# A macaron layer on eight cores: block 0's down projection in f16 halves, and new orders ahead of the loop

## What was changed

Block 0 joins the blocks whose down projection runs in f16 halves; block 3 stays in f32. Its three hidden chunks get the steps HP0 0 to 2 on ScalarE and GpSimd. The steps ahead of the loop stand in a new order on all four engines; apart from the HP0 steps the lists hold the same steps.

```diff
-SPLIT = (1,2)
+SPLIT = (0,1,2)
...
 TENSOR_BEFORE = each(
-    "weights 0", "warm 0", "weights 1", "warm 1", "T0 0", "warm 2", "weights 2", "warm 3", "H0 0", "H0 1", "T0 1", "H0 2", "fqT 0", "biases 0", "H0 3",
-    "H0 4", "wvT 0", "T0 2", "H0 5", "D0 0", "H0 6", "H0 7", "T0 3", "H0 8", "fkT 0", "wvS 0", "D0 1", "H0 9",
-    "H0 10", "MH 0", "H0 11", "T1 0", "D0 2", "TQ 0", "V 0", "K 0", "qp 0", "D0 3", "MH 1", "T1 1", *maxima(0, 0, 2),
-    "T1 2", "K 1", *maxima(0, 2, 3), "MH 2", *maxima(0, 3, 4), "K 2", *maxima(0, 4, 6), "qp 3", *maxima(0, 6, 7),
-    "T1 3", *maxima(0, 7, 8), "V 2", *maxima(0, 8, 9), "qp 1", "K 3", "V 3", *maxima(0, 9, 11), "qp 7", "qp 4",
-    "qp 2", *maxima(0, 11, 12), "c 0", *maxima(0, 12, 13), "bout 0", *maxima(0, 13, 15), "fvT 0", *maxima(0, 15, 16),
-    "V 1", *maxima(1, 0, 1), "qp 6", *maxima(1, 1, 2), "G 0", "G 1", *maxima(1, 2, 3), "G 2", "G 3", "nm 0", "qp 5",
-    "scores 0", *maxima(1, 3, 6), "scores 1", *maxima(1, 6, 10))
+    "weights 0", "warm 0", "weights 1", "warm 1", "T0 0", "warm 2", "weights 2", "warm 3", "H0 0", "H0 1", "H0 2", "T0 1", "fqT 0", "T0 2", "fkT 0",
+    "biases 0", "H0 3", "H0 4", "H0 5", "wvT 0", "D0 0", "MH 1", "MH 2", "T0 3", "H0 6", "H0 7", "bout 0", "H0 8",
+    "H0 9", "H0 10", "D0 1", "MH 0", "T1 0", "H0 11", "TQ 0", "K 0", "fvT 0", "D0 2", "qp 0", "D0 3", "T1 1",
+    *maxima(0, 0, 2), "c 0", "wvS 0", "K 1", *maxima(0, 2, 3), "T1 2", "qp 1", *maxima(0, 3, 4), "K 2",
+    *maxima(0, 4, 5), "G 0", "G 1", *maxima(0, 5, 8), "qp 2", "T1 3", *maxima(0, 8, 9), "V 1", *maxima(0, 9, 11),
+    "K 3", "qp 4", *maxima(0, 11, 12), "qp 6", *maxima(0, 12, 14), "qp 7", *maxima(0, 14, 16), "qp 3", "G 2", "G 3",
+    *maxima(1, 0, 1), "qp 5", *maxima(1, 1, 2), "V 2", "nm 0", "V 0", "V 3", "scores 0", *maxima(1, 2, 5), "scores 1",
+    *maxima(1, 5, 10))
...
 VECTOR_BEFORE = each(
...
-    *maxima(0, 12, 16), *maxima(1, 0, 1), "V 1", "shift 0", *maxima(1, 2, 3), *maxima(1, 1, 2), "nm 0",
-    *maxima(1, 3, 7), "scores 0", *maxima(1, 7, 8), "scores 1", *maxima(1, 9, 10), *maxima(1, 8, 9))
...
+    *maxima(0, 11, 16), "shift 0", *maxima(1, 0, 2), "nm 0", "V 2", "V 0", "V 3", *maxima(1, 2, 6), "scores 0",
+    *maxima(1, 7, 8), *maxima(1, 6, 7), *maxima(1, 9, 10), "scores 1", *maxima(1, 8, 9))
 POOL_BEFORE = each(
-    "ln0 0", "ln0 1", "ln0 2", "ln0 3", "HP0 3", "HP0 4", "HP0 5", "HP0 6", "ln1 0", "HP0 7", "HP0 8", "ln1 1",
-    "ln1 2", "ln1 3", "bv_fo 0", "qp 2", "xb 0", "qp 3", "qp 4", "qp 6", "qp 5", "scores 0", "qp 7", "scores 1")
+    "ln0 0", "ln0 1", "ln0 2", "HP0 0", "ln0 3", "HP0 1", "HP0 2", "bv_fo 0", "HP0 3", "HP0 4", "HP0 5", "ln1 0",
+    "HP0 6", "HP0 7", "HP0 8", "ln1 1", "ln1 2", "ln1 3", "qp 7", "qp 6", "qp 3", "qp 2", "xb 0", "scores 0", "qp 4",
+    "scores 1", "qp 5")
```

More of the change, by code:

```diff
@@ L92 @@
-    "T1 3", *maxima(0, 7, 8), "V 2", *maxima(0, 8, 9), "qp 1", "K 3", "V 3", *maxima(0, 9, 11), "qp 7", "qp 4",
-    "qp 2", *maxima(0, 11, 12), "c 0", *maxima(0, 12, 13), "bout 0", *maxima(0, 13, 15), "fvT 0", *maxima(0, 15, 16),
-    "V 1", *maxima(1, 0, 1), "qp 6", *maxima(1, 1, 2), "G 0", "G 1", *maxima(1, 2, 3), "G 2", "G 3", "nm 0", "qp 5",
-    "scores 0", *maxima(1, 3, 6), "scores 1", *maxima(1, 6, 10))
-SCALAR_BEFORE = each(
[6 rows of a table removed]
-VECTOR_BEFORE = each(
[L104 to L107, removed]
-    *maxima(0, 12, 16), *maxima(1, 0, 1), "V 1", "shift 0", *maxima(1, 2, 3), *maxima(1, 1, 2), "nm 0",
-    *maxima(1, 3, 7), "scores 0", *maxima(1, 7, 8), "scores 1", *maxima(1, 9, 10), *maxima(1, 8, 9))
[3 rows of a table added]
@@ new lines @@
+VECTOR_BEFORE = each(
+    "ln0 0", "norm0 0", "ln0 1", "T0 0", "ln0 2", "H0 0", "norm0 1", "ln0 3", "H0 1", "H0 2", "T0 1", "biases 0",
+    "H0 3", "T0 2", "H0 4", "wvT 0", "D0 0", "ln1 0", "H0 5", "H0 6", "T0 3", "H0 7", "H0 8", "D0 1", "H0 9", "ln1 1",
+    "H0 10", "K 0", "H0 11", "D0 2", "ln1 2", "qp 0", "D0 3", "ln1 3", "c 0", *maxima(0, 1, 2), *maxima(0, 0, 1),
+    *maxima(0, 2, 3), "K 1", *maxima(0, 3, 4), "qp 1", *maxima(0, 4, 5), "K 2", *maxima(0, 5, 11), "V 1", "K 3",
+    *maxima(0, 11, 16), "shift 0", *maxima(1, 0, 2), "nm 0", "V 2", "V 0", "V 3", *maxima(1, 2, 6), "scores 0",
+    *maxima(1, 7, 8), *maxima(1, 6, 7), *maxima(1, 9, 10), "scores 1", *maxima(1, 8, 9))
```

## The program it belongs to

```python
x = L0_attn_z                                   # (1, 2048, 128)
x = x + 0.5 * ffn(layernorm(x))                 # the first FFN, hidden width 384
x = x + attention(layernorm(x))                 # 16 heads of width 64, over all 2048 tokens
x = x + 0.5 * ffn(layernorm(x))                 # the second FFN

def ffn(x):
    h = silu(einsum('bsd,hd->bsh', x, wg)) * einsum('bsd,hd->bsh', x, wu)
    return einsum('bsh,dh->bsd', h, wd)         # the down projection
```

## The kernel as it stood

| | before |
|---|---|
| median time of the runs | 245.87 us |
| time of the profiled execution | 245.54 us |
| its span | 243.7 us |
| TensorE busy | 233.4 us (96%) |
| ScalarE busy | 174.9 us (72%) |
| GpSimd busy | 166.3 us (68%) |
| VectorE busy | 157.8 us (65%) |
| share of TensorE in the chain that ended last | 86% |

### Profiler output for the unedited kernel

How to read it: one execution, slowest core, us unless ns; L and a number is a source line. 1 busy time by engine, 2 the same in 40 slices (tenths; PEclk the granted TensorE clock), 3 DMA queues, 4 the chain that set the end, 5 groups by cost and what they waited for, 6 DMA issues and landing times.

```text
span 243.7 us, 4407 instructions; the slowest of 8 cores (242.0 to 243.7 us)
## 1 busy us (share of the span) xinstructions
PE 233.4 (96%) x1579; PEld 153.0 (63%) x1579; DVE 157.8 (65%) x381; ACT 174.9 (72%) x250; POOL 166.3 (68%) x129
## 2 busy tenths in 40 slices
PE   7899999999899999999999999999999999999695
PEld 7779877586655556656555666655565664564494
DVE  1697858997787777566667756665775635434342
ACT  3488988878957786687588668758866788888301
POOL 6436943819797888687678868867886886776310
PEclk9999999999999999999999999999999999999889
DMA  5960001232100000000000000000000000000000
GB/s 146 221 140 4 1 3 43 65 88 46 24 0 0 3 0 0 3 1 0 0 3 0 0 5 0 0 3 1 0 3 1 0 3 1 3 3 0 0 3 23
DMA packets 6926, 5.11 MB, mean 21 GB/s; under 512 B 1127, under 2 KB 6456, under 8 KB 6904
## 3 DMA queue, kind: packets, MB, share of 16 engines
q1 hardware_dynamic: 5960, 4.24, 7.5%
q10 hardware_dynamic: 944, 0.59, 0.9%
HBM read 3.09 MB, written 0.13 MB: 13 GB/s over the span
## 4 chain that ended last, share of the span: by engine, by line
PE 86%; DVE 6%; DMA 3%; issue 2%; ACT 1%; POOL 1%; DVEq 0%; ACTq 0%; POOLq 0%
PE banks L921 14%; PE banks L1096 12%; PE banks L1097 12%; PE banks L1163 12%; PE banks L1142 9%; PE banks L913 5%; PE banks L984 3%; PE banks L902 3%; PE banks L1126 3%; DVE X L847 3%; PE banks L1173 2%; DMA X<-in_z 2%; PE banks L1008 2%; PE banks L1020 2%; PE banks L1036 1%
## 5 line engine op out<-in xcount | busy, mean ns | idle before, releaser
L482 POOL TENSOR_TENSOR Pl<-work,Ph 128x1024 f16<-128x1024 f32 (+1 forms) x64 | 127.3, 2005 | 34.6 <-ACT work L643 34.5
L756 DVE TENSOR_REDUCE pm<-banks 128x1 f32<-128x512 f32 x128 | 86.4, 689 | 32.2 <-PE banks L921 31.7
L638 ACT ACTIVATE Ph<-banks 128x1024 f16<-128x1024 f32 x64 | 65.9, 1030 | 40.1 <-PE banks L1097 40.1
L643 ACT ACTIVATE work<-banks 128x1024 f32<-128x1024 f32 x64 | 66.3, 1035 | 0.0
L921 PE MATMUL banks<-KK,QQ 128*128 128x512 f32 x128 | 61.5, 497 | 2.0 <-DVE X L847 1.2
L1096 PE MATMUL banks<-QQ,KK 128*128 128x512 f32 x128 | 51.4, 402 | 0.9 <-DVE QL L823 0.5
L1097 PE MATMUL banks<-QL,K 66*128 66x512 f32 x128 | 50.8, 397 | 0.0
L921 PEld LDWEIGHTS banks<-KK,QQ 128*128 128x128 f32 x128 | 23.6, 189 | 24.4 <-DVE pm L756 11.8
L1142 PE MATMUL banks<-Ph,TT 128*128 128x512 f16 x128 | 37.6, 383 | 0.5 <-ACT work L643 0.5
L1163 PE MATMUL banks<-Pl,TT 128*32 128x512 f16 x256 | 33.5, 382 | 0.6 <-POOL Pl L482 0.6
L1166 PE MATMUL banks<-Pl,ones 128*32 128x512 f16 x128 | 33.4, 382 | 0.0
(11 more groups left out here) (134 smaller groups left out, 283.3 us busy)
## 6 DMA issues: line engine op xcount, KB each, us to landing
X<-in_z SPq DMA_DIRECT2D x4, 256.0 KB, 7.1
QQ<-QQ SPq DMA_DIRECT2D x16, 64.0 KB, 2.0
fo_u<-in_fco_w SPq DMA_DIRECT2D x1, 512.0 KB
K<-KK SPq DMA_DIRECT2D x4, 128.0 KB, 2.3
fq<-in_fcq_w SPq DMA_DIRECT2D x1, 256.0 KB, 4.3
fk<-in_fck_w SPq DMA_DIRECT2D x1, 256.0 KB, 4.9
fv<-in_fcv_w SPq DMA_DIRECT2D x1, 256.0 KB, 5.6
w_int<-in_w_gate ACTq DMA_DIRECT2D x1, 192.0 KB, 4.8
```

The source lines that it names most:

```text
L482: nc.gpsimd.tensor_tensor(Pl[:, t % RING, part], Pf[:, t % 2, part], Ph[:, t % RING, part], ALU.subtract).then_inc(lo_ready, 1)
L638: nc.scalar.activation(Ph[:, t % RING, :].rearrange("p (k q) -> p k q", k=KPS), scores, ACT.Exp)
L643: nc.scalar.activation(Pf[:, t % 2, :].rearrange("p (k q) -> p k q", k=KPS), scores, ACT.Exp).then_inc(exp_done, 1)
L756: return nc.vector.reduce_max(pm[:, block_ % 2, tile, chunk:chunk + 1], full, AXX)
```

## Measured

Change in run time: +2.4%.

The changed kernel takes 251.56 us (median of four runs, 250.68 to 252.14) against 245.88 us before: 1.0237 times as long, 95% interval 1.0207 to 1.0267. The profiled execution takes 252.14 us with a span of 250.3 us on its slowest core, core 2. One of the four runs, 251.86 us, counts as slow (one die over 1% longer than the other, at a lower clock) and is left out of the ratio.

What follows compares the result with a forecast made beforehand. TensorE was taken to set the time ahead of the loop and in it. Gains of 1.23 and 0.54 us, together 1.8, less 0.5 and 0.3 us, net about 1.0 us: 244.8 us forecast, range 243.7 to 246.0.

Steps and rivals of the forecast that it cites:

- the saving on TensorE: Ahead of the loop: block 0's down projection falls from 2.68 us in f32 to 1.45 in f16 halves, 1.23 us off TensorE.
- the covered wait: Ahead of the first scores: two value projections of 0.84 us each cover TensorE's 0.54 us wait for VectorE's shift rows.
- 0.5 us of stalls of TensorE ahead of the loop: Charge for three more ScalarE copies, three GpSimd subtractions and hidden chunk 9 held longer on VectorE: 0.5 us.
- 0.3 us for more work of VectorE at the loop's start: Charge for three value corrections and one more maximum following the shift copy on VectorE: 0.3 us.
- The way to slower: Ahead of the loop: late ScalarE copies and VectorE's backlog, 2.5 us of stalls outrun the gain, 246.6 us; slower: chance 0.13.
- what is gained or lost ahead of the loop arrives at the end undiminished: TensorE leads in the loop too, so any gain or loss ahead of it should reach the total time in full.

## Review

### Why the prediction was wrong

**The main cause: the new orders.** With the new orders alone, block 0 still in f32, the kernel took 251.79 us, 1.023 (1.0203 to 1.0256) times the kernel before; the whole change took 251.56 us, 1.0237 times. They lengthen the stage ahead of the loop over scores, exponentials and products, and the start of this loop, and the clock falls behind the waits. On cores of the changed kernel whose clock never fell that is about 3 us: 1.3 us more from the first hidden matmul to the first scores, 1.9 us more from there to the first product, 0.2 us less behind it. On the slowest core of the profiled execution it is 2.3 us up to the first scores and 1.9 us up to the first product, and each fall of the clock in the loop adds about 1.5 us to a core.

**Step that held: the saving on TensorE.** 1.23 us were forecast off block 0's down projection; in the timelines it fell from 2.84 to 1.50 us. In the new orders the split took 1.0 us off the way to the first scores, 51.2 to 50.2 us, but only on cores 3, 5, 6 and 7. On the other four VectorE's normalisation of block 1 collides with the split's first subtraction on GpSimd (2.05 us instead of 1.11), and nothing is left of the gain: 51.15 us. With this normalisation one step earlier in VectorE's list, and two maxima exchanged, the six cores whose clock held came to 50.1 to 50.2 us. In the old orders the split alone made the kernel slower, 247.99 against 246.26 us.

**Step that held: the covered wait.** Two value projections were to cover TensorE's wait of 0.54 us for VectorE's shift rows ahead of the first scores; it is gone, as forecast.

**Step that failed first: 0.5 us of stalls of TensorE ahead of the loop.** The term was sized mainly from how full ScalarE and GpSimd are. What counted was where a step stands in an engine's list: TensorE's idle time between first hidden matmul and first scores rose from 0.54 to 3.33 us on the slowest core (48.86 us less 48.32 busy, 51.14 less 47.81), and to 2.37 us on a core without that collision (50.21 less 47.84). One wait of 1.05 us is for ScalarE's copy that the first query projection needs; by the chain of waits this copy comes behind a hidden chunk and a load of ScalarE's function table of 1.28 us, as before. But block 0's transposes and a value projection, which stood in TensorE's list between the last hidden chunk and this projection, now stand elsewhere. That this place causes the wait was read from the trace and the lists and not tried alone.

**Step that failed next: 0.3 us for more work of VectorE at the loop's start.** The way from the first scores to the first product grew by 1.9 us. The forecast counted three value corrections and one more maximum; it did not ask which PSUM bank the first product needs. The order gave it a bank whose maximum stands last in VectorE's list ahead of the loop, behind three others and VectorE's half of a subtraction, 1.47 us. With this maximum and the one ahead of that subtraction exchanged, and nothing else, the first product came 7.5 us after the first scores instead of 8.8, and the kernel took 249.67 us. With the whole end of the lists as before it still took 251.63 us, since VectorE then had the value corrections ahead of the shift rows and the scores waited 1.8 us for these: the load on VectorE had moved, and cost time at both places.

**What the forecast left out: the clock.** It took TensorE's rate as given and put nothing on this. In the changed kernel four of eight cores ran at a granted 0.50, 1.2 of 2.4 GHz, somewhere in 70 to 77 us, right behind waits of 0.76 and 1.17 us; in the kernel before, with waits of 0.54 and 0.84 us at the loop's start, none did. With the two maxima exchanged none did at this place either. From the first product to the end cores needed 174.4 us with no fall, 175.9 to 176.0 with one, 177.2 to 177.4 with two. As the slowest core sets the time, falls on some cores are enough. Which core falls is in part chance: the second fall, near the end, comes behind the same three waits in both kernels, the longest 0.9 us, and struck two cores before and four after. The Trainium skill ("TensorE: Matmul & The Clock Gate", "What's actually happening") says that TensorE's clock is throttled by default and that activity releases it, between two levels; the trace agrees on the levels, with 1.00 and 0.50 and mixed values only where a stretch holds both.

**The way to slower, named but priced too low.** It had late copies on ScalarE and VectorE's backlog at the loop's start, at 246.6 us and a chance of 0.13. Both happened; its price left the clock out. That what is gained or lost ahead of the loop arrives at the end undiminished held only on cores whose clock did not fall.

What stays open: the orders alone, with the f32 projection, also raise TensorE's busy time up to the first scores from 48.3 to 49.0 us, which no run took apart. And on the changed kernel's slowest core the chain of waits stays on GpSimd from 18.3 to 32.5 us, almost without a break: the split's subtractions, and 4.4 us of bias products that the new order puts ahead of block 1's subtractions. With the orders alone the chain follows TensorE there. No run moved the bias products back.

### What to carry to other kernels

A shorter step on the leading engine is worth what its feeders can follow: ask where their new steps stand in their lists, and what each then delivers later, rather than how full they are. At the seam between two stages look up which buffer the first step of the new stage takes and who empties it last. And price a wait of TensorE with the clock that it may cost on some of the cores, since the slowest one counts.

### What the runs showed of the hardware

VectorE and GpSimd can hold each other up when they run at once. Timeline after, block 1's normalisation (VectorE) and the split's first subtraction (GpSimd), core 2:

```profile
14.98 2.05 DVE L692 TENSOR_SCALAR XN<-X,meanvar,rstd 128x128 f32<-128x128 f32 x4
...
15.80 1.15 POOL L474 TENSOR_TENSOR work<-Ph,work 128x512 f16<-128x512 f32 x1
```

The same on core 6:

```profile
14.30 1.10 DVE L692 TENSOR_SCALAR XN<-X,meanvar,rstd 128x128 f32<-128x128 f32 x4
...
15.11 1.30 POOL L474 TENSOR_TENSOR work<-Ph,work 128x512 f16<-128x512 f32 x1
```

On four cores VectorE took 2.05 us and GpSimd 1.15, on the other four 1.11 and 1.31, from the same program; with the subtraction left out VectorE took 1.10 us. GpSimd begins 0.8 us after VectorE on all eight. So the one loses time while the other runs, and which one differs from core to core. The Trainium skill ("SBUF — State Buffer", "Who interferes with whom") says that such a VectorE operation can take a port pair that it shares with GpSimd, that whoever issues first has it for the whole instruction, and that the other blocks. The trace agrees: VectorE's 0.94 us lost are nearly GpSimd's 1.15. At the loop's start VectorE's second half share, beside a GpSimd subtraction that began 0.26 us ahead of it, took 1.47 us, where it took 0.68 us in the kernel before; the first one took 1.16 us before and 1.09 after, each beside such a subtraction.

The falls of the clock up to the first product and at the loop's end came behind waits of TensorE, but not on every core. After one wait of 2.35 or of 2.56 us seven of eight cores fell, after 1.8 us six, after 0.97 us two. After 1.22 us ahead of block 1's transposes none of four cores fell in the changed kernel, and one of five did with the two maxima exchanged. After 0.76 and 1.17 us in close sequence four fell, and two with the orders alone. After 0.51, 0.59 and 0.89 us at the loop's end two fell before and four in the changed kernel. Whether a short wait costs a core its clock differed from core to core in one execution, and the slowest of eight counts.
